# Moving the lag transposes to a shared PSUM bank, giving the gather its own, and keeping masked scores in PSUM, in the spectral stage of a decoder layer

## The chip, the cores and the metric

The kernel runs on one core of one Trainium2 chip. The metric is device time in microseconds (us) of that core. The engines are named as the profile names them: PE (TensorE matmul), PEld (its weight loads), DVE (VectorE), ACT (ScalarE), POOL (GpSimd) and SP (SyncE, which here only issues transfers).

## The reference, cut to what matters

The input is 32 sequences of 64 tokens by 512 features. Three blocks follow one another; the change is in the second and third.

```python
x = x + attn_block(layernorm(x))      # quantised weights, low-rank additions
# second block: Q = layernorm(x), K = V = ctx, 8 heads
corr = ifft(fft(q) * conj(fft(k))).real        # per head, over the 64 positions
w, idx = top_k(corr.transpose(0, 1, 3, 2), 8)  # 8 best lags for each feature
w = softmax(w)
for i in range(8):
    g = minimum(idx[:, :, None, :, i] + pos, L - 1)
    out = out + w[..., i] * take_along_axis(v, g)   # clamped shift of v
x = x + out
# third block: top-1 routed low-rank experts
logits = einsum('bsd,ed->bse', layernorm(x), route_w)
topk_v, topk_idx = top_k(logits, 1)
wh = one_hot(topk_idx) * topk_v [..., None] * einsum('bsd,erd->bser', h, A)
x = x + einsum('bser,eor->bso', wh, Bw)
```

## The kernel before, in words

The 2,048 tokens are 16 tiles (`TT`) of 128 tokens, two sequences each. A long dense part (attention and feed-forward, three matmul passes for each product) fills most of the time. The spectral stage, where the change is, runs after it as a software pipeline. `slots` counts v from 1 to 18, and in slot v four tiles are in work: tile v at stage 0 (correlation and its best lags), tile v-1 at stage 1 (lag weights applied), tile v-2 at stage 2 (third layer norm, router) and tile v-3 at stage 3 (expert product, result). The letter t below is always a tile. Tile 0's stage 0 is done inside the last dense group.

Every engine works through a list that is written out by hand: `piece` in each engine's block. Nothing is reordered, so an instruction that waits on a semaphore holds back all that stands behind it on its engine. The lists for slot v are:

- PE: `pe_kc`(v), `pe_q`(v), `pe_lags`(v-1), `pe_expert`(v-3), `pe_kn`(v), `pe_cyclic`(v-1), `pe_negacyclic`(v-1), `pe_corr`(v), `pe_turn_h`(v-2), `pe_route`(v-2), `pe_gather`(v-1) twice, `pe_turn_wh`(v-2).
- ACT: copies of kc(v), lags(v-1), kn(v), then xh3(v-2), wns(v-1), x3t(v-2), xq(v+1), the two exponentials of `act_exp`(v), and wht(v-2) (`act_expert`).
- DVE: `dve_weigh`(v-1), `dve_stats`(v-2), `dve_product`(v), `dve_rstd`(v-2), `dve_cyclic`(v-1), `dve_final`(v-3), `dve_top`(v), `dve_sum`(v), `dve_route`(v-2), `dve_mark`(v), `dve_x3`(v-1).
- POOL: `pool_pow`(v-2), `pool_negacyclic`(v-1), `pool_divide`(v).
- SP: `sp_ctx`(v) loads the context tile, `sp_store`(v-3) writes the result.

The tensor `ps` holds the eight PSUM banks. The stage uses CORR (0), LAGS (1), QW (2 and 3), MISC (4), ROUTE (5) and KW (6 and 7). LAGS is used twice for each tile: the four transposes of the lag weights `wl` (line 843) are written there and ACT copies them to `wts` (line 865); later `pe_gather` (line 896) sums the tile's output in the same bank and `dve_x3` (line 905) reads it. MISC holds the transposes of the normalised rows (line 913, copied at line 920) and the expert product (line 965, read by `dve_final`, line 977).

The router's choice is made on DVE in `dve_route`: largest logit `mx` (line 939), logits masked by their priority `sc` (line 942), its maximum `m2` (line 945), the weight `rw` (line 947), and the weighted rows `wh` (line 953). All of `mx`, `sc`, `m2` and `rw` are in SBUF.

Of the kernel before, what the change touches and what calls it, by code (L numbers as in the profile page):

```python
# [13 lines left out]
P = 128  # L14
# [83 lines left out]
def build(nc, x, ctx_in, codes, scale_nat, scale_rows, lora_attn, lora_h, lora_ft, lora_down_b,  # L98
# [91 lines left out]
    x3t = two("x3t")  # L190
    mx, sc, m2, rw = two("mx", (8,)), two("sc", (E,)), two("m2", (8,)), two("rw", (E,))
    wh, wht = two("wh", (P,)), two("wht", (P,))
# [5 lines left out]

    CORR, LAGS, QW, MISC, ROUTE, KW = 0, 1, 2, 4, 5, 6

# [434 lines left out]
    top_done, less_done, topd_done = sem("top_done"), sem("less_done"), sem("topd_done")  # L635
    marked, exp_done, summed, divided = sem("marked"), sem("exp_done"), sem("summed"), sem("divided")
    weighed, lag_turned, lag_copied = sem("weighed"), sem("lag_turned"), sem("lag_copied")
    wc_ready, wn_ready, wn_copied = sem("wc_ready"), sem("wn_ready"), sem("wn_copied")
# [71 lines left out]
    def pe_q(pe, t, b):  # L710
        pe.wait_ge(xq_done, t + 1)
        if t == 0:
            pe.wait_ge(kn_copied, 1)
        elif t == 1:
            pe.wait_ge(hmul_done, 2 * NG * NCH)
        else:
            pe.wait_ge(pcyc, t - 1)
        by_sequence(pe, q_bank(t), SPEC, xq[:, b]).then_inc(q_ready, 1)

    def pe_kc(pe, t, b, h):  # L720
        pe.wait_ge(ctx_in_s[b], 16 * h + 16)
        if t == 0:
            pe.wait_ge(const_in, 48)
            pe.wait_ge(folded, PER * NG)
        elif t == 1:
            pe.wait_ge(prod, 1)
        else:
            pe.wait_ge(wn_copied, t - 1)
        by_sequence(pe, KW, KCYC, ctx[:, b]).then_inc(kc_ready, 1)
# [45 lines left out]
    def dve_top(dve, t, b):  # L775

        corr = ps[:, CORR].rearrange("p (r l) -> p r l", l=L)
        dve.wait_ge(corr_ready, t + 1)
        if real(2 * (t - 1)):
            dve.wait_ge(exp_done, 2 * (t - 1))  # L780
# [18 lines left out]

    def act_exp(act, t, b):  # L800
        act.wait_ge(topd_done, t + 1)
        flat = topd[:, b].rearrange("p r k -> p (r k)")
        nc.scalar.activation(flat, flat, ACT.Exp).then_inc(exp_done, 1)
        act.wait_ge(less_done, t + 1)
        if real(t - 1):
            act.wait_ge(divided, t - 1)
        nc.scalar.activation(ex[:, b], cd[:, b], ACT.Exp).then_inc(exp_done, 1)

    def dve_sum(dve, t, b):
        dve.wait_ge(exp_done, 2 * t + 1)  # L810
        if real(t - 1):
            dve.wait_ge(divided, t - 1)
        nc.vector.tensor_reduce(zs[:, b], topd[:, b], AX.X, ALU.add).then_inc(summed, 1)
        dve.wait_ge(summed, 2 * t + 1)
        nc.vector.reciprocal(rz[:, b], zs[:, b]).then_inc(summed, 1)

    def pool_divide(pool, t, b):
        pool.wait_ge(exp_done, 2 * t + 2)
        pool.wait_ge(summed, 2 * t + 2)
# [14 lines left out]
    def pe_lags(pe, t, b):  # L834

        pe.wait_ge(weighed, t + 1)
        if t == 0:
            pe.wait_ge(added, 4 * NCH * NG)
        if real(t):
            pe.wait_ge(x3_done, t)  # L840
        for j in range(KT):
            ch = slice(j * P, (j + 1) * P)
            mm = nc.tensor.transpose(ps[:, LAGS, ch], wl[:, b, ch], eye[:])  # L843
        mm.then_inc(lag_turned, 1)
# [15 lines left out]
    def act_lags(act, t, b):  # L860
        act.wait_ge(lag_turned, t + 1)
        if real(t - 1):
            act.wait_ge(wc_ready, t - 1)
            act.wait_ge(wn_ready, t - 1)
        nc.scalar.copy(wts[:, b], ps[:, LAGS]).then_inc(lag_copied, 1)

# [20 lines left out]
    def pe_gather(pe, t, b, k):  # L887

        if k == 0:
            pe.wait_ge(lag_copied, t + 1)  # L890
            pe.wait_ge(pcyc, t + 1)
        else:
            pe.wait_ge(pneg, 2 * t + 2)
        mat, src = ((OUT, pc), (OUT_N, pn))[k]
        for s in range(2):
            mm = nc.tensor.matmul(ps[s * L:(s + 1) * L, LAGS], spec[:, mat, 0:L], src[:, b, s],
                                  start=(k == 0), stop=(k == 1))
# [3 lines left out]
    def dve_x3(dve, t, b):  # L901
        dve.wait_ge(gathered, t + 1)
        if real(t - 1):
            dve.wait_ge(fin_done, t - 1)
        nc.vector.tensor_tensor(x3[:, b], tile_of(acc, t), ps[:, LAGS], ALU.add).then_inc(x3_done, 1)

    def pe_turn_h(pe, t, b):
        pe.wait_ge(xh3_done, t + 1)
        if real(t):
            pe.wait_ge(fin_done, t)  # L910
        for j in range(KT):
# [20 lines left out]
    def dve_route(dve, t, b):  # L932

        logits = ps[:, ROUTE, P:P + E]
        n = 4 * t
        dve.wait_ge(routed_in, t + 1)
        if real(4 * (t - 1)):
# [3 lines left out]
        dve.wait_ge(prio_set, E)  # L941
        nc.vector.scalar_tensor_tensor(out=sc[:, b], in0=logits, scalar=mx[:, b, 0:1], in1=prio[:],
                                       op0=ALU.is_equal, op1=ALU.mult).then_inc(route, 1)
        dve.wait_ge(route, n + 2)
        nc.vector.max(m2[:, b], sc[:, b]).then_inc(route, 1)
        dve.wait_ge(route, n + 3)
        nc.vector.scalar_tensor_tensor(out=rw[:, b], in0=sc[:, b], scalar=m2[:, b, 0:1],
                                       in1=mx[:, b, 0:1].to_broadcast([P, E]), op0=ALU.is_equal,
# [13 lines left out]
    def pe_expert(pe, t, b):  # L962
        pe.wait_ge(wh_copied, t + 1)
        pe.wait_ge(h_copied, t + 1)
        nc.tensor.matmul(ps[:, MISC], wht[:, b], eb[:], start=True, stop=True).then_inc(expert, 1)  # L965
# [18 lines left out]

    def slots(e, piece, first=1):


        for v in range(first, TT + DEEP):
            def at(stage):

                t = v - stage
                return (t, t % 2, t // 2) if 0 <= t < TT else None
            piece(at)
# [6 lines left out]
    with nc.Block() as block:  # L1000

        @block.sync
        def _(sp):
# [35 lines left out]
            def piece(at):  # L1039
                if a := at(0):  # L1040
                    sp_ctx(sp, a[0], a[1])
                if a := at(3):
                    sp_store(sp, a[0], a[1])
            slots(sp, piece, 0)
            for b in range(2):
# [3 lines left out]
        def _(pool):  # L1049
# [37 lines left out]
            def piece(at):  # L1087
                if a := at(2):
                    pool_pow(pool, *a[:2])
                if a := at(1):  # L1090
                    pool_negacyclic(pool, *a[:2])
                if a := at(0):
                    pool_divide(pool, *a[:2])
# [3 lines left out]
        def _(act):  # L1097
# [20 lines left out]
            def body(g, gp, m, ahead):  # L1118
                for c in range(NCH):
# [19 lines left out]
                    else:  # L1139
# [12 lines left out]
            pairs(act, body)  # L1152
            act_exp(act, 0, 0)
            act.wait_ge(added, 4 * NCH * NG)

            def piece(at):
                if a := at(0):
# [3 lines left out]
                if a := at(0):  # L1161
                    act_kn(act, *a[:2])
# [4 lines left out]
                if a := at(2):  # L1167
                    act_turn_h(act, *a[:2])
                if a := at(-1):
                    act_normalise_x2(act, *a[:2])  # L1170
                if a := at(0):
                    act_exp(act, *a[:2])
# [5 lines left out]
        def _(dve):  # L1178
# [72 lines left out]
            def piece(at):  # L1251
                if a := at(1):
                    dve_weigh(dve, *a[:2])
                if a := at(2):
                    dve_stats(dve, *a[:2])
                if a := at(0):
                    dve_product(dve, *a[:2])
# [4 lines left out]
                if a := at(3):  # L1262
                    dve_final(dve, *a)
                if a := at(0):
                    dve_top(dve, *a[:2])
                    dve_sum(dve, *a[:2])
                if a := at(2):
                    dve_route(dve, *a[:2])
                if a := at(0):
                    dve_mark(dve, *a[:2])  # L1270
# [5 lines left out]
        def _(pe):  # L1276
# [59 lines left out]
            def piece(at):  # L1336
                if a := at(0):
                    pe_kc(pe, *a)
                    pe_q(pe, *a[:2])
# [4 lines left out]
                if a := at(0):  # L1344
                    pe_kn(pe, *a[:2])
                if a := at(1):
                    pe_cyclic(pe, *a[:2])
                    pe_negacyclic(pe, *a[:2])
                if a := at(0):
                    pe_corr(pe, *a[:2])  # L1350
                if a := at(2):
                    pe_turn_h(pe, *a[:2])
                    pe_route(pe, *a[:2])
                if a := at(1):
                    pe_gather(pe, *a[:2], 0)
                    pe_gather(pe, *a[:2], 1)
                if a := at(2):
# [60 lines left out]
```

## Time and profile before

| what | value |
|---|---|
| median of 3 runs | 934.58 us (934.45 to 938.98) |
| profiled execution, its own time | 935.97 us |
| its span in the profile | 934.2 us |
| mean granted TensorE clock | 0.97 of full speed |
| PE busy | 827.9 us (89%) |
| DVE busy | 567.6 us (61%) |
| ACT busy | 393.4 us (42%) |
| POOL busy | 205.2 us (22%) |

The profile is of one execution. The span goes from its first recorded instruction to its last, and 1.77 us of the execution's own time lie outside it. Busy shares are averages over the dense part and the spectral stage, which have different limits. The spectral slots begin near 691 us.

### The profile page before, as it was taken

Reading aid. Unit: us, or ns where it says so; the run is one execution under the profiler, and the core shown is the slowest. Engines: PE = TensorE matmul, PEld = TensorE weight load, DVE = VectorE, ACT = ScalarE, POOL = GpSimd, SP = SyncE. Lnnn points to the kernel's source line nnn. Section 1 sums busy time; section 2 is a strip of 40 time slices with the busy share of each in tenths; the row PEclk is TensorE's granted clock in tenths of the full one; section 3 lists DMA queues with packets and bytes.
Section 4 is the critical chain, followed back from the end, with each engine's and each line's share of the span. In section 5 each row is a group of like instructions: output and inputs, shape, how many; then the busy total and the mean of one; then the engine's idle time right before and its main releaser. Section 6 shows DMA issues by size and latency. Waiting matters only on the chain. (4 is left out here: it accounts for less than half of the span.)

```text
span 934.2 us, 10840 instructions
## 1 busy us (share of the span) xinstructions
PE 827.9 (89%) x3548; PEld 574.4 (61%) x3548; DVE 567.6 (61%) x1327; ACT 393.4 (42%) x675; POOL 205.2 (22%) x187
## 2 busy tenths in 40 slices
PE   2577769899999999999999999999968888888875
PEld 0233357677777777777777777787744434444432
DVE  3777556665456456456456456423467788787783
ACT  3666545544344344444443443211214444544431
POOL 2000001122222222222222222222113323223221
PEclk9799989999999999999999999999979999999997
DMA  5422111211111111111112111010000101101100
GB/s 157 127 71 78 45 51 31 69 49 50 45 49 49 46 47 50 46 39 58 46 38 61 46 38 45 1 66 1 11 1 12 45 24 46 46 24 46 39 19 34
DMA packets 26551, 43.06 MB, mean 46 GB/s; under 512 B 4368, under 2 KB 6576, under 8 KB 26496
## 3 DMA queue, kind: packets, MB, share of 16 engines
q1 hardware_dynamic: 26496, 42.37, 14.7%
q8 instruction: 29, 0.48, 0.2%
q14 instruction: 26, 0.21, 0.1%
HBM read 38.16 MB, written 4.19 MB: 45 GB/s over the span
## 5 line engine op out<-in xcount | busy, mean ns | idle before, releaser
L478 PE MATMUL ps<-x_hi,w_hi 128*128 128x512 f32 x448 | 189.9, 424 | 2.4 <-DVE x_lo L526 2.4
L480 PE MATMUL ps<-x_hi,w_lo 128*128 128x512 f32 x448 | 175.4, 392 | 0.0
L479 PE MATMUL ps<-x_lo,w_hi 128*128 128x512 f32 x448 | 175.1, 391 | 0.0
L602 DVE TENSOR_TENSOR acc<-acc,ps 128x512 f32<-128x512 f32 x112 | 75.7, 685 | 78.8 <-PE ps L480 78.8
L365 POOL TENSOR_TENSOR w_lo<-wt,w_hi 128x512 fp32r<-128x512 f32 x42 | 54.7, 1303 | 274.7 <-ACT w_hi L360 274.7
L593 POOL TENSOR_TENSOR h_lo<-hf,h_hi 128x512 fp32r<-128x512 f32 x56 | 72.1, 1287 | 177.7 <-ACT h_hi L588 177.4
L478 PEld LDWEIGHTS ps<-x_hi,w_hi 128*128 128x128 f32 x448 | 84.3, 188 | 30.2 <-issue 13.9
L581 DVE TENSOR_TENSOR hf<-hf,ps 128x512 f32<-128x512 f32 x56 | 38.4, 687 | 101.1 <-PE ps L480 101.1
L479 PEld LDWEIGHTS ps<-x_lo,w_hi 128*128 128x128 f32 x448 | 84.4, 188 | 25.2 <-issue 8.7
L480 PEld LDWEIGHTS ps<-x_hi,w_lo 128*128 128x128 f32 x448 | 84.4, 188 | 18.0
L575 ACT ACTIVATE hf<-ps 128x512 f32<-128x512 f32 x56 | 33.5, 597 | 143.7 <-PE ps L480 143.7
L478 PE MATMUL ps<-w_hi,h_hi 128*128 128x512 f32 x224 | 88.3, 394 | 4.1 <-DVE acc L602 4.1
L588 ACT CAST h_hi<-hf 128x512 fp32r<-128x512 f32 x56 | 34.7, 620 | 129.0 <-DVE hf L581 128.9
L479 PE MATMUL ps<-w_lo,h_hi 128*128 128x512 f32 x224 | 88.1, 393 | 0.0
L480 PE MATMUL ps<-w_hi,h_lo 128*128 128x512 f32 x224 | 88.0, 393 | 0.0
L453 PE MATMUL ps<-w,wt 128*128 128x512 f32 x96 | 49.1, 659 | 16.1 <-DVE wt L305 9.7
L885 POOL TENSOR_TENSOR pn<-wns,kn 128x512 f32<-128x512 f32 x32 | 40.0, 1270 | 73.8 <-ACT wns L871 73.8
L284 DVE SCALAR_TENSOR_TENSOR piece_c<-piece_c,piece_a 128x512 f32<-128x512 f32 x58 | 41.1, 709 | 22.2 <-ACT piece_c L273 18.4
L287 DVE SCALAR_TENSOR_TENSOR piece_d<-piece_d,piece_c 128x512 f32<-128x512 f32 x58 | 52.9, 912 | 2.0
L280 DVE SCALAR_TENSOR_TENSOR piece_a<-piece_a,piece_b 128x512 f32<-128x512 f32 x58 | 47.5, 819 | 10.7 <-ACT piece_b L267 10.1
L478 PEld LDWEIGHTS ps<-w_hi,h_hi 128*128 128x128 f32 x224 | 42.6, 190 | 13.4 <-issue 4.5
L351 DVE TENSOR_TENSOR wt<-wt,ps 128x512 f32<-128x512 f32 x42 | 28.7, 682 | 35.6 <-PE ps L320 35.6
(120 smaller groups left out, 1378.4 us busy)
## 6 DMA issues: line engine op xcount, KB each, us to landing
codes_sb<-in_codes SPq DMA_DIRECT2D x58, 256.0 KB, 2.6
scale_sb<-in_scale_rows SPq DMA_DIRECT2D x92, 128.0 KB, 2.9
acc<-in_x SPq DMA_DIRECT2D x4, 1024.0 KB, 5.8
ctx<-in_ctx SPq DMA_DIRECT2D x16, 256.0 KB, 2.6
out<-fin SPq DMA_DIRECT2D x16, 256.0 KB, 2.0
lft<-in_lora_ft SPq DMA_DIRECT2D x56, 16.0 KB, 1.9
spec<-in_spectral SPq DMA_DIRECT2D x1, 448.0 KB, 3.3
rt<-in_router SPq DMA_DIRECT2D x1, 272.0 KB, 3.6
```

Source lines behind the costliest of these rows:

```text
L280: nc.vector.scalar_tensor_tensor(out=piece_a[:, b], in0=piece_a[:, b], scalar=KA, in1=piece_b[:, b], op0=ALU.add, op1=ALU.min).then_inc(mi ...
L284: nc.vector.scalar_tensor_tensor(out=piece_c[:, b], in0=piece_c[:, b], scalar=-SHIFT, in1=piece_a[:, b], op0=ALU.add, op1=ALU.min).then_in ...
L287: nc.vector.scalar_tensor_tensor(out=piece_d[:, b], in0=piece_d[:, b], scalar=KD, in1=piece_c[:, b], op0=ALU.add, op1=ALU.max).then_inc(mi ...
L365: nc.gpsimd.tensor_tensor(w_lo[gp][:, k], wt[:, b], w_hi[gp][:, k].bitcast(F32), ALU.subtract).then_inc(lo_done, 1)
L453: mm = nc.tensor.matmul(ps[:, kt, :], wt[:, u % 2, kt * P:(kt + 1) * P], w3[:, o], start=(u == KT), stop=False)
L478: nc.tensor.matmul(bank, hi, rhs_hi, start=start, stop=False)
L479: nc.tensor.matmul(bank, hi, rhs_lo, start=False, stop=False)
L480: return nc.tensor.matmul(bank, lo, rhs_hi, start=False, stop=stop)
L581: nc.vector.tensor_tensor(hf[:, i], hf[:, i], ps[:, 2 * i + 1], ALU.mult).then_inc(hmul_done, 1)
L593: nc.gpsimd.tensor_tensor(h_lo[:, c % 2, i], hf[:, i], h_hi[:, c % 2, i].bitcast(F32), ALU.subtract).then_inc(hlo_done, 1)
L602: nc.vector.tensor_tensor(tile, tile, ps[:, 4 + s % 2], ALU.add).then_inc(added, 1)
L885: nc.gpsimd.tensor_tensor(pn[:, b, s], wns[:, b, s], kn[:, b, s], ALU.mult).then_inc(pneg, 1)
```

## The change

The order of work on PE, ACT, DVE and POOL stays as it was. What differs:

- `pe_lags` writes its transposes to MISC and not to the bank that was LAGS. It no longer waits for `x3_done` of the tile before, and waits for `h_copied` t-1. `act_lags` reads MISC.
- `pe_expert`, which also writes MISC and stands right behind `pe_lags` on PE, waits for `lag_copied` (of the same slot) and no longer for `h_copied`.
- `pe_gather` has bank 1, now GATHER, for itself; its first part waits for `x3_done` t and no longer for `lag_copied`.
- `sc` lies in the ROUTE bank of PSUM and not in SBUF.
- `sp_ctx` stands at stage -1: in slot v the load of tile v+1 is asked for, ahead of the store.
- `act_exp` is two functions with a semaphore each (`top_exp`, `exp_done`), called one behind the other. `slots` begins at 0 and each piece states its first tile; some pieces are named one by one. The waits of `pe_q` and `pe_kc` are written with other cases for t = 0, which are not reached (t = 0 and t = 1 have lines of their own, t > 1 is as before).

```diff
@@ -196,7 +196,7 @@
     ps = st.enter_context(nc.psum_tensor("ps", [P, 8, CH], F32))
 
 
-    CORR, LAGS, QW, MISC, ROUTE, KW = 0, 1, 2, 4, 5, 6
+    CORR, GATHER, QW, MISC, ROUTE, KW = 0, 1, 2, 4, 5, 6
 
 
     started = sem("started")
...
@@ -797,17 +802,19 @@
             mm = nc.vector.match_replace(rows(mark, b)[:, r], top[:, b, r], corr[:, r], MARK)
         mm.then_inc(marked, 1)
 
-    def act_exp(act, t, b):
+    def act_exp_top(act, t, b):
         act.wait_ge(topd_done, t + 1)
         flat = topd[:, b].rearrange("p r k -> p (r k)")
-        nc.scalar.activation(flat, flat, ACT.Exp).then_inc(exp_done, 1)
+        nc.scalar.activation(flat, flat, ACT.Exp).then_inc(top_exp, 1)
+
+    def act_exp(act, t, b):
         act.wait_ge(less_done, t + 1)
         if real(t - 1):
             act.wait_ge(divided, t - 1)
         nc.scalar.activation(ex[:, b], cd[:, b], ACT.Exp).then_inc(exp_done, 1)
 
     def dve_sum(dve, t, b):
-        dve.wait_ge(exp_done, 2 * t + 1)
+        dve.wait_ge(top_exp, t + 1)
         if real(t - 1):
             dve.wait_ge(divided, t - 1)
         nc.vector.tensor_reduce(zs[:, b], topd[:, b], AX.X, ALU.add).then_inc(summed, 1)
...
@@ -836,11 +843,11 @@
         pe.wait_ge(weighed, t + 1)
         if t == 0:
             pe.wait_ge(added, 4 * NCH * NG)
-        if real(t):
-            pe.wait_ge(x3_done, t)
+        if real(t - 1):
+            pe.wait_ge(h_copied, t - 1)
         for j in range(KT):
             ch = slice(j * P, (j + 1) * P)
-            mm = nc.tensor.transpose(ps[:, LAGS, ch], wl[:, b, ch], eye[:])
+            mm = nc.tensor.transpose(ps[:, MISC, ch], wl[:, b, ch], eye[:])
         mm.then_inc(lag_turned, 1)
 
     def pe_cyclic(pe, t, b):
...
@@ -862,7 +869,7 @@
         if real(t - 1):
             act.wait_ge(wc_ready, t - 1)
             act.wait_ge(wn_ready, t - 1)
-        nc.scalar.copy(wts[:, b], ps[:, LAGS]).then_inc(lag_copied, 1)
+        nc.scalar.copy(wts[:, b], ps[:, MISC]).then_inc(lag_copied, 1)
 
     def act_negacyclic(act, t, b):
         act.wait_ge(wn_ready, t + 1)
...
@@ -887,13 +894,14 @@
     def pe_gather(pe, t, b, k):
 
         if k == 0:
-            pe.wait_ge(lag_copied, t + 1)
             pe.wait_ge(pcyc, t + 1)
+            if real(t):
+                pe.wait_ge(x3_done, t)
         else:
             pe.wait_ge(pneg, 2 * t + 2)
         mat, src = ((OUT, pc), (OUT_N, pn))[k]
         for s in range(2):
-            mm = nc.tensor.matmul(ps[s * L:(s + 1) * L, LAGS], spec[:, mat, 0:L], src[:, b, s],
+            mm = nc.tensor.matmul(ps[s * L:(s + 1) * L, GATHER], spec[:, mat, 0:L], src[:, b, s],
                                   start=(k == 0), stop=(k == 1))
         if k == 1:
             mm.then_inc(gathered, 1)
...
@@ -902,12 +910,12 @@
         dve.wait_ge(gathered, t + 1)
         if real(t - 1):
             dve.wait_ge(fin_done, t - 1)
-        nc.vector.tensor_tensor(x3[:, b], tile_of(acc, t), ps[:, LAGS], ALU.add).then_inc(x3_done, 1)
+        nc.vector.tensor_tensor(x3[:, b], tile_of(acc, t), ps[:, GATHER], ALU.add).then_inc(x3_done, 1)
 
     def pe_turn_h(pe, t, b):
         pe.wait_ge(xh3_done, t + 1)
-        if real(t):
-            pe.wait_ge(fin_done, t)
+        if real(t + 0):
+            pe.wait_ge(fin_done, t + 0)
         for j in range(KT):
             ch = slice(j * P, (j + 1) * P)
             mm = nc.tensor.transpose(ps[:, MISC, ch], xh3[:, b, ch], eye[:])
...
@@ -932,6 +940,7 @@
     def dve_route(dve, t, b):
 
         logits = ps[:, ROUTE, P:P + E]
+        sc = ps[:, ROUTE, 3 * P:3 * P + E]
         n = 4 * t
         dve.wait_ge(routed_in, t + 1)
         if real(4 * (t - 1)):
...
@@ -939,12 +948,12 @@
         nc.vector.max(mx[:, b], logits).then_inc(route, 1)
         dve.wait_ge(route, n + 1)
         dve.wait_ge(prio_set, E)
-        nc.vector.scalar_tensor_tensor(out=sc[:, b], in0=logits, scalar=mx[:, b, 0:1], in1=prio[:],
+        nc.vector.scalar_tensor_tensor(out=sc, in0=logits, scalar=mx[:, b, 0:1], in1=prio[:],
                                        op0=ALU.is_equal, op1=ALU.mult).then_inc(route, 1)
         dve.wait_ge(route, n + 2)
-        nc.vector.max(m2[:, b], sc[:, b]).then_inc(route, 1)
+        nc.vector.max(m2[:, b], sc).then_inc(route, 1)
         dve.wait_ge(route, n + 3)
-        nc.vector.scalar_tensor_tensor(out=rw[:, b], in0=sc[:, b], scalar=m2[:, b, 0:1],
+        nc.vector.scalar_tensor_tensor(out=rw[:, b], in0=sc, scalar=m2[:, b, 0:1],
                                        in1=mx[:, b, 0:1].to_broadcast([P, E]), op0=ALU.is_equal,
                                        op1=ALU.mult).then_inc(route, 1)
         dve.wait_ge(route, n + 4)
...
@@ -961,7 +970,7 @@
 
     def pe_expert(pe, t, b):
         pe.wait_ge(wh_copied, t + 1)
-        pe.wait_ge(h_copied, t + 1)
+        pe.wait_ge(lag_copied, min(t + 3, TT))
         nc.tensor.matmul(ps[:, MISC], wht[:, b], eb[:], start=True, stop=True).then_inc(expert, 1)
 
     def act_expert(act, t, b):
...
@@ -982,14 +991,13 @@
 
     DEEP = 3
 
-    def slots(e, piece, first=1):
-
-
-        for v in range(first, TT + DEEP):
-            def at(stage):
+    def slots(e, piece):
+
+        for v in range(TT + DEEP):
+            def at(stage, first=0):
 
                 t = v - stage
-                return (t, t % 2, t // 2) if 0 <= t < TT else None
+                return (t, t % 2, t // 2) if first <= t < TT else None
             piece(at)
 
     LEAD = ATT + PER
...
@@ -1037,11 +1045,13 @@
                 sp.dma_start(dst[:], src).then_inc(const_in, 16)
 
             def piece(at):
-                if a := at(0):
+                if a := at(-1, 2):
                     sp_ctx(sp, a[0], a[1])
                 if a := at(3):
                     sp_store(sp, a[0], a[1])
-            slots(sp, piece, 0)
+            for t in range(2):
+                sp_ctx(sp, t, t)
+            slots(sp, piece)
             for b in range(2):
                 sp.wait_ge(out_s[b], 16 * TT // 2)
 
```

## Rows read from the trace of the kernel before

**Rows 1.** Window of one slot: width, busy (instructions) of PE, PEld, DVE, ACT, POOL, then granted clock.

```profile
723.00:737.00 14.00, 12.10 (x65) 6.12 (x63) 11.39 (x45) 6.77 (x10) 4.10 (x4) 1.00 0.11 38
```

**Rows 2.** Timeline of one slot (start us, us, engine line), its ring of waits.

```profile
724.33 0.66 PE L843 MATMUL ps<-eye,wl 128*128 128x128 f32 x4 [0.54 <-DVE wl L831]
...
724.83 1.02 PE L965 MATMUL ps<-eb,wht 128*128 128x512 f32 x2
...
725.03 0.59 ACT L865 COPY wts<-ps 128x512 f32<-128x512 f32 x1 [1.03 <-PE ps L843]
...
725.78 1.13 PE L700 MATMUL ps<-ctx,spec 64*128 64x512 f32 x4
...
726.96 1.01 ACT L745 COPY kn<-ps 128x1024 f32<-128x1024 f32 x1 [1.34 <-PE ps L700]
...
729.13 2.00 PE L767 MATMUL ps<-spec,pp 128*128 128x64 f32 x16
...
731.16 1.15 DVE L782 MAX8 top<-ps 128x8 f32<-128x64 f32 x8 [1.53 <-PE ps L767]
...
734.25 1.04 POOL L822 TENSOR_TENSOR en<-ex,rz 128x512 f32<-128x512 f32 x1 [1.42 <-ACT ex L807]
734.28 1.03 PE L896 MATMUL ps<-pn,spec 128*64 128x512 f32 x4
...
734.41 0.90 DVE L947 SCALAR_TENSOR_TENSOR rw<-sc,m,mx 128x8 f32<-128x8 f32 x1
735.35 0.29 DVE L953 TENSOR_TENSOR wh<-ps,rw 128x128 f32<-128x128 f32 x1
...
735.69 0.33 PE L960 MATMUL ps<-eye,wh 128*128 128x128 f32 x1 [0.39 <-DVE wh L953]
...
735.95 1.13 PE L700 MATMUL ps<-ctx,spec 64*128 64x512 f32 x4
...
736.91 1.02 PE L700 MATMUL ps<-xq,spec 64*128 64x512 f32 x4
...
737.74 0.69 DVE L831 SCALAR_TENSOR_TENSOR wl<-mark,en 128x512 f32<-128x512 f32 x1
...
738.48 0.66 PE L843 MATMUL ps<-eye,wl 128*128 128x128 f32 x4 [0.54 <-DVE wl L831]
```

**Rows 3.** Timeline of the last slots: router steps with POOL idle, and an expert product that waits.

```profile
916.99 0.23 DVE L942 SCALAR_TENSOR_TENSOR sc<-ps,mx,prio 128x8 f32<-128x8 f32 x1
...
917.45 0.23 DVE L947 SCALAR_TENSOR_TENSOR rw<-sc,m,mx 128x8 f32<-128x8 f32 x1
...
917.71 0.29 DVE L953 TENSOR_TENSOR wh<-ps,rw 128x128 f32<-128x128 f32 x1
...
918.90 0.27 ACT L971 COPY wht<-ps 128x128 f32<-128x128 f32 x1 [3.41 <-PE ps L960]
...
919.22 1.13 PE L965 MATMUL ps<-eb,wht 128*128 128x512 f32 x2 [0.35 <-ACT wht L971]
```

**Rows 4.** Line 947 over the whole span (duration ns min/median/max, first and last start).

```profile
L947 DVE SCALAR_TENSOR_TENSOR rw<-sc,m,mx x16: 225/891/953, 720.3 to 927.5; 128x8 f32<-128x8 f32 x16
```

**Rows 5.** Timelines of the dense part and of slot 1: DVE beside a working POOL.

```profile
254.61 0.69 DVE L602 TENSOR_TENSOR acc<-acc,ps 128x512 f32<-128x512 f32 x1 [0.60 <-PE ps L480]
...
254.74 1.28 POOL L593 TENSOR_TENSOR h_lo<-hf,h_hi 128x512 fp32r<-128x512 f32 x1 [6.44 <-ACT h_hi L588]
...
255.22 1.36 DVE L280 SCALAR_TENSOR_TENSOR piece_a<-piece_a,piece_b 128x512 f32<-128x512 f32 x1
...
708.40 1.04 POOL L822 TENSOR_TENSOR en<-ex,rz 128x512 f32<-128x512 f32 x1 [1.42 <-ACT ex L807]
...
708.57 0.22 DVE L797 MATCH_REPLACE8 mark<-top,ps 128x64 f32<-128x64 f32 x1
```

**Rows 6.** SP's issue of a context load, and the page's time from issue to landing.

```profile
730.10 0.38 SPq L694 DMA_DIRECT2D ctx<-in_ctx  x1
...
ctx<-in_ctx SPq DMA_DIRECT2D x16, 256.0 KB, 2.6
```

More of the change, by code:

```diff
@@ L190, in build @@
     x3t = two("x3t")
-    mx, sc, m2, rw = two("mx", (8,)), two("sc", (E,)), two("m2", (8,)), two("rw", (E,))
+    mx, m2, rw = two("mx", (8,)), two("m2", (8,)), two("rw", (E,))
     wh, wht = two("wh", (P,)), two("wht", (P,))
@@ L636, in build @@
     marked, exp_done, summed, divided = sem("marked"), sem("exp_done"), sem("summed"), sem("divided")
+    top_exp = sem("top_exp")
     weighed, lag_turned, lag_copied = sem("weighed"), sem("lag_turned"), sem("lag_copied")
@@ L715, in pe_q @@
             pe.wait_ge(hmul_done, 2 * NG * NCH)
+        elif t > 1:
+            pe.wait_ge(pcyc, t - 1)
         else:
-            pe.wait_ge(pcyc, t - 1)
+            pe.wait_ge(prod, t)
         by_sequence(pe, q_bank(t), SPEC, xq[:, b]).then_inc(q_ready, 1)
@@ L726, in pe_kc @@
             pe.wait_ge(prod, 1)
+        elif t > 1:
+            pe.wait_ge(wn_copied, t - 1)
         else:
-            pe.wait_ge(wn_copied, t - 1)
+            pe.wait_ge(kn_copied, t)
         by_sequence(pe, KW, KCYC, ctx[:, b]).then_inc(kc_ready, 1)
@@ L778, in dve_top @@
         dve.wait_ge(corr_ready, t + 1)
-        if real(2 * (t - 1)):
-            dve.wait_ge(exp_done, 2 * (t - 1))
+        if real(t - 1):
+            dve.wait_ge(exp_done, t - 1)
         for r in range(8):
@@ L817, in pool_divide @@
     def pool_divide(pool, t, b):
-        pool.wait_ge(exp_done, 2 * t + 2)
+        pool.wait_ge(exp_done, t + 1)
         pool.wait_ge(summed, 2 * t + 2)
@@ L838, in pe_lags @@
             pe.wait_ge(added, 4 * NCH * NG)
-        if real(t):
-            pe.wait_ge(x3_done, t)
+        if real(t - 1):
+            pe.wait_ge(h_copied, t - 1)
         for j in range(KT):
             ch = slice(j * P, (j + 1) * P)
-            mm = nc.tensor.transpose(ps[:, LAGS, ch], wl[:, b, ch], eye[:])
+            mm = nc.tensor.transpose(ps[:, MISC, ch], wl[:, b, ch], eye[:])
         mm.then_inc(lag_turned, 1)
@@ L1091, in piece @@
                     pool_negacyclic(pool, *a[:2])
-                if a := at(0):
+                if a := at(0, 1):
                     pool_divide(pool, *a[:2])
@@ L1152, in _ @@
             pairs(act, body)
+            act_exp_top(act, 0, 0)
             act_exp(act, 0, 0)
@@ L1156, in piece @@
             def piece(at):
-                if a := at(0):
+                if a := at(0, 1):
                     act_kc(act, *a[:2])
@@ L1160, in piece @@
                     act_lags(act, *a[:2])
-                if a := at(0):
+                if a := at(0, 1):
                     act_kn(act, *a[:2])
@@ L1168, in piece @@
                     act_turn_h(act, *a[:2])
-                if a := at(-1):
+                if a := at(-1, 2):
                     act_normalise_x2(act, *a[:2])
-                if a := at(0):
+                if a := at(0, 1):
+                    act_exp_top(act, *a[:2])
+                if a := at(0, 1):
                     act_exp(act, *a[:2])
@@ L1255, in piece @@
                     dve_stats(dve, *a[:2])
-                if a := at(0):
+                if a := at(0, 1):
                     dve_product(dve, *a[:2])
@@ L1263, in piece @@
                     dve_final(dve, *a)
-                if a := at(0):
+                if a := at(0, 1):
                     dve_top(dve, *a[:2])
+                if a := at(0, 1):
                     dve_sum(dve, *a[:2])
@@ L1268, in piece @@
                     dve_route(dve, *a[:2])
-                if a := at(0):
+                if a := at(0, 1):
                     dve_mark(dve, *a[:2])
@@ L1336, in piece @@
             def piece(at):
-                if a := at(0):
+                if a := at(0, 1):
                     pe_kc(pe, *a)
+                if a := at(0, 1):
                     pe_q(pe, *a[:2])
@@ L1343, in piece @@
                     pe_expert(pe, *a[:2])
-                if a := at(0):
+                if a := at(0, 1):
                     pe_kn(pe, *a[:2])
@@ L1347, in piece @@
                     pe_cyclic(pe, *a[:2])
+                if a := at(1):
                     pe_negacyclic(pe, *a[:2])
-                if a := at(0):
+                if a := at(0, 1):
                     pe_corr(pe, *a[:2])
@@ L1352, in piece @@
                     pe_turn_h(pe, *a[:2])
+                if a := at(2):
                     pe_route(pe, *a[:2])
@@ L1355, in piece @@
                     pe_gather(pe, *a[:2], 0)
+                if a := at(1):
                     pe_gather(pe, *a[:2], 1)
```

## The prediction

> **What bounds the kernel now.** The page's busy shares cannot tell, since they mix the dense part with the spectral stage, and the diff touches the latter alone. So I went to the window of one slot: PE is busy 12.10 of 14.00 us and DVE 11.39, both with holes, at a granted clock of 1.00, that is 2.4 GHz [rows 1]. No engine is full; a ring of waits sets the pace. The timeline of one slot shows it. The lag transposes start at 724.33 and again at 738.48, a period of 14.15 us [rows 2]. Going back from the second: it waited 0.54 us for the DVE multiply `wl` (line 831, 737.74). DVE works without a gap from `top` (731.16), through the exponent inputs, the router (lines 939 to 953), `mark` and `x3`, to `wl`. `top` waited for PE's correlation (729.13). On PE that stands behind two spectra of the lag weights, the second of which needs the copy of `kn` out of the shared bank pair (726.96, waited 1.34 us for PE), and this stands behind the `kn` matmuls (725.78), behind the expert product (724.83), behind the lag transposes (724.33) [rows 2]. The ring is closed, with no slack in it:
>
> - transposes to expert 0.50, expert to `kn` 0.95, `kn` to its copy 1.18, copy to correlation 2.17, correlation to `top` 2.03, `top` to `wl` 6.58, `wl` to transposes 0.74: 14.15 us [rows 2].
>
> Whatever is put on this ring lengthens every slot, and whatever is off it costs nothing.
>
> **The expert's new wait (added, on the ring).** PE's order is transposes, expert, `kn`. The expert product now waits for the copy of the lags out of MISC, which runs on ACT from 725.03 for 0.59 us, to 725.62 [rows 2]. A product released by an ACT copy starts 0.05 us behind its end (918.90 + 0.27 against 919.22) and its pair takes 1.13 us there, where the unreleased pair takes 1.02 [rows 2, 3]. So the expert starts at about 725.67 and ends at 726.80; `kn` starts 0.07 before the expert's end, as now (725.85 against 725.78), hence at 726.73 and not 725.78 [rows 2]. That is +0.95 us; were the weight load hidden as before it would be +0.84. Queued behind it are `kn`, both lag spectra and the correlation, and for them ACT's copy of `kn` and DVE's `top`: all on the ring. It happens where a slot has both transposes and an expert product, v = 3 to 16: 14 slots. In slot 16 nothing of stage 0 is left, but the lag spectra of the last tile still stand behind the expert product, so it counts too. 14 x 0.95 = **+13.3 us** (11.8 by the lower end).
>
> **Scores in PSUM (a stall removed, on the ring).** `rw` takes 0.90 us in the steady slot and 0.23 in the drain [rows 2, 3]. It starts at 734.41, while POOL's `en` runs from 734.25 to 735.29, and ends at 735.31: it ran as long as POOL did. It has two SBUF tensors as inputs, `sc` and `mx`. The dense part shows the same in one place: beside a POOL multiply from 254.74 to 256.02, a DVE operation on two SBUF tensors lasts 1.36 us, and one on an SBUF tensor and PSUM keeps its 0.69 [rows 5]. With `sc` in PSUM `rw` becomes one of the second kind. From its start to that of `wh` passes 0.94 us now and 0.26 in the drain [rows 2, 3], so it saves 0.68 us. The median of its 16 is 891 ns and its minimum 225 [rows 4]; the two in slots 16 and 17 have no `en` beside them, which leaves slots 2 to 15: 14 x 0.68 = **-9.5 us**. Here the Trainium skill ("SBUF — State Buffer", section on SBUF's two separate sides) says that DVE with two SBUF inputs and GpSimd exclude each other for a whole instruction. By it the saving would be the same.
>
> Does the ring pass all of it on? `wh` and the first of `mark` now run beside `en`. `wh` reads PSUM and one SBUF tensor, and a match-and-replace beside POOL's `en` took 0.22 in slot 1 [rows 5]; if `mark` had to wait for `en`'s end instead, 0.42 of the 0.68 would be lost. `x3` needs the gather, which ends at 735.31 [rows 2], and would start at 736.46. PE must have `q` out of the way: `q` ends at 737.93 now, and the transpose of `wh` ahead of it waited 0.39 us for DVE [rows 2], so PE comes forward by nearly 0.4 to 737.55 or so, before the new end of `wl` at 738.43 - 0.68 = 737.75. The saving passes whole, and 0.2 us more would not.
>
> **The price of PSUM as `sc`'s home.** One instruction writes it and two read it. Reading: the same operation in the same shape takes 0.23 us with PSUM as input (line 942) and 0.23 with SBUF (line 947, drain) [rows 3]. No row shows DVE writing PSUM. Below, I take 0 (a gain is excluded as the steps wait for one another); above, a whole further 0.23 us a slot, 3.2 us in 14. The nearest row is the equal pair, so I take 0.
>
> The page "VectorE: DVE Perf Modes" of the Trainium skill (section on the TRN2 errata) gives a fixed part of 58 cycles from SBUF and 120 from PSUM at 0.96 GHz. By it two reads would add, as an estimate, 0.13 us a slot, 1.8 us in all, and the sum would be +5.6; the equal pair above speaks against it.
>
> **The other edits, each 0.** The transposes lose a wait for `x3_done`: `x3` stands ahead of `wl` on DVE, so it was met when `wl` was. Their new wait (`h_copied`, a tile copied in the slot before) and the gather's (`x3_done` of the tile before, done a slot ago) are met long before. The gather loses a wait for the lag copy, which was done 8 us earlier. The context load is issued on SP at 730.10 and lands 2.6 us later, at 732.7, and PE wants it at 735.95 [rows 2, 6]: it had 3.2 us to spare, and one slot more changes nothing. On SP it is now ahead of the store in the slot's list, but its own wait is for `kn` of the tile whose buffer it takes (726.91 at the latest), before the store's result exists, so it holds up no store. Without that cover it would cost at most the landing, 2.6 us, once. `act_exp` in two parts and the new `slots` issue the same instructions in the same order.
>
> **The sum.** 13.3 - 9.5 = +3.8 us, a slot of 14.42 against 14.15. The profiled execution took 935.97 us (span 934.2, 1.77 outside), so this one would take 939.8. The median shown lies 1.4 below the profiled time, hence **938.4 us**, +0.4%. Half a per cent, 4.7 us, is about what a measurement of this kernel can tell from no change.
>
> **Rivals.**
> - *PSUM accesses cost DVE a fixed extra.* For: nothing in the trace shows a DVE write to PSUM. Against: the equal pair. It decides from 0.06 us a slot (0.9 us in 14); at 0.23 the time is 934.6 + 3.8 + 3.2 = 941.6. The skill's errata table named above is this rival with 940.2, as an estimate. Chance 0.17.
> - *`rw` is not released,* because `mx` and the pointer scalar `m2` are still in SBUF, or `mark` stalls in its place: the change doesn't do there what it can. +13.3 for `rw`, 934.6 + 13.3 = 947.9; for `mark`, 3.8 + 14 x 0.42, 944.3. Against: `acc<-acc,ps` unhurt beside POOL [rows 5]. Chance 0.08.
> - *The expert's wait is absorbed (the other side).* It would be so if `kn` did not set the correlation: then only the saving stays, 934.6 - 9.5 = 925.1. It decides from where the wait costs less than 0.35 us a slot (0.68 less 4.7/14). For: PE has holes of some 2 us in each slot. Against: ACT waited 1.34 us for `kn`, and every hole is itself a wait on the ring. Chance 0.07.
> - *The clock.* The new hole of 0.7 us a slot lowers TensorE's clock to its other level, 1.2 GHz, for part of each slot. For: PE would be busy 12.10 of 14.42 us and not of 14.15, with one more hole. Against: the clock is 1.00 with holes of 0.54, 0.39 and more in the slot already [rows 1, 2]. A correlation at half the clock costs some 2 us more; in 2 of the 14 slots, 4 us and 942.4. Chance 0.05.
>
> **How the numbers follow.** The forecast has 0.63, and its own range is 936.8 (lower end of the wait) to 940. Of it I put 0.57 within half a per cent and 0.06 beyond. Faster has only the absorbed wait, 0.07. The same: 0.57, and 0.03 from a small PSUM price or one slot's clock, 0.60. Slower is the rest, 0.33. The range goes from 935.0 to 942.5: it takes in the PSUM bound and the clock case and leaves out the two far ones, and a little on each side.
>
> **What would show it.** In the profile after: expert product behind the ACT copy of the lags in each slot, with PE idle about 0.7 us; `rw` at 0.23 beside `en`; `kn` some 2.4 us behind the start of the transposes, not 1.45; transposes every 14.4 us; context loads one slot sooner with no one's wait changed. It is wrong if `rw` stays near 0.9, if `sc` or `m2` grow, or if the start of `kn` moves by less.

## The result, and the profile after

The changed kernel took 940.07 us (median of 12 runs, 938.94 to 942.76) beside 934.52 us (median of 12) for the kernel before, measured beside it. The ratio is 1.0056, with a 95% interval of 1.0043 to 1.0069: a little slower, by 5.2 us (5.5 between the medians), small but clear of no change. The profiled execution took 940.61 us (span 938.8), 4.64 more than that of before.

The timeline of one slot of the changed kernel, the counterpart of [rows 2] (start us, us, engine line, operation; line numbers have moved by 1 to 9):

```profile
722.91 0.66 PE L850 MATMUL ps<-eye,wl 128*128 128x128 f32 x4 [0.33 <-DVE wl L838]
...
723.60 0.59 ACT L872 COPY wts<-ps 128x512 f32<-128x512 f32 x1 [0.82 <-PE ps L850]
...
724.33 1.10 PE L974 MATMUL ps<-eb,wht 128*128 128x512 f32 x2 [0.77 <-ACT wts L872]
...
725.36 1.13 PE L701 MATMUL ps<-ctx,spec 64*128 64x512 f32 x4
...
726.53 1.01 ACT L750 COPY kn<-ps 128x1024 f32<-128x1024 f32 x1 [2.35 <-PE ps L701]
...
728.70 2.00 PE L772 MATMUL ps<-spec,pp 128*128 128x64 f32 x16
...
730.74 1.15 DVE L787 MAX8 top<-ps 128x8 f32<-128x64 f32 x8 [1.53 <-PE ps L772]
...
733.52 0.23 DVE L951 SCALAR_TENSOR_TENSOR ps<-ps,mx,prio 128x8 f32<-128x8 f32 x1
...
733.82 1.04 POOL L829 TENSOR_TENSOR en<-ex,rz 128x512 f32<-128x512 f32 x1 [1.42 <-ACT ex L814]
...
734.00 0.23 DVE L956 SCALAR_TENSOR_TENSOR rw<-ps,m,mx 128x8 f32<-128x8 f32 x1
734.26 0.29 DVE L962 TENSOR_TENSOR wh<-ps,rw 128x128 f32<-128x128 f32 x1
...
736.65 0.68 DVE L838 SCALAR_TENSOR_TENSOR wl<-mark,en 128x512 f32<-128x512 f32 x1
...
737.39 0.66 PE L850 MATMUL ps<-eye,wl 128*128 128x128 f32 x4 [0.33 <-DVE wl L838]
```

Both effects are to be seen. `rw` runs 0.23 us in the middle of POOL's `en`, where it had lasted until `en` ended. And PE, done with the transposes, waits 0.77 us for ACT's copy before the expert product, so `kn` starts 2.45 us behind the transposes and not 1.45 [rows 2]. `top` to `wl` has become 5.91 us from 6.58. The period is 14.48 us in this slot (14.50 in most others), and was 14.15 (14.14 in most).

Where the 4.64 us went, from the starts of the transposes in the two traces:

| stretch | before | after | difference |
|---|---|---|---|
| span's start to the transposes of slot 1 (dense part, not changed) | 697.90 | 697.15 | -0.75 |
| slot 1 to slot 2 | 12.93 | 12.92 | -0.01 |
| slot 2 to slot 3 (only `rw` acts) | 13.50 | 12.84 | -0.66 |
| slot 3 to slot 16, 13 periods | 183.91 | 188.68 | +4.77 |
| slot 16's transposes to the end of the execution (935.97 and 940.61) | 27.73 | 29.02 | +1.29 |

The first row differs from one execution to the next. Of the 13 periods, 12 are 0.35 longer (4.2), and one of 14.75 in the changed kernel against one of 14.20 in the kernel before makes up the rest.

In slot 16 the clock matters. First a window, then PE's timeline there, of the changed kernel (the columns of the window are those of [rows 1], then DMA share and GB/s):

```profile
909.00:924.00 15.00, 10.85 (x38) 4.28 (x36) 7.29 (x30) 3.28 (x6) 3.09 (x4) 0.77 0.05 17
```

```profile
911.59 0.90 PE L850 MATMUL ps<-eye,wl 128*128 128x128 f32 x4 [2.25 <-DVE wl L838]
913.26 2.05 PE L974 MATMUL ps<-eb,wht 128*128 128x512 f32 x2 [0.77 <-ACT wts L872]
915.24 3.68 PE L701 MATMUL ps<-wts,spec 64*128 64x512 f32 x8
```

and of the kernel before:

```profile
905.00:920.00 15.00, 10.21 (x40) 4.35 (x38) 8.95 (x36) 3.52 (x6) 3.09 (x4) 0.89 0.05 19
```

```profile
908.24 0.66 PE L843 MATMUL ps<-eye,wl 128*128 128x128 f32 x4 [2.46 <-DVE wl L831]
908.73 1.49 PE L965 MATMUL ps<-eb,wht 128*128 128x512 f32 x2
910.15 3.17 PE L700 MATMUL ps<-wts,spec 64*128 64x512 f32 x8
```

PE was idle for 2.25 us ahead of those transposes (2.46 before), and then for 0.77 more. The clock fell to its lower level ahead of that second hole, within the transposes (0.90 us where they take 0.66): from 911.9 to 918.6 its granted clock was 0.50, that is 1.2 GHz, and the expert product took 2.05 us where it takes 1.10. In the kernel before, the clock fell there too, for about half as long (0.50 from 909.2 to 912.5). In the slots between, the clock of the changed kernel stayed at 1.00 in spite of the new hole (700.3 to 911.8).

### The profile page after: what moved, and what is told of

Its sections match the earlier page's. It is cut to its first block and busy times, and to the rows that moved or that the text cites. A ratio compares the mean times of both kernels' runs of the same rounds, so it can differ in the third digit from the quotient of the medians.

```text
span 938.8 us, 10838 instructions
## 1 busy us (share of the span) xinstructions
PE 830.3 (88%) x3548; PEld 574.4 (61%) x3548; DVE 558.8 (60%) x1327; ACT 393.6 (42%) x675; POOL 205.7 (22%) x187
## 5 line engine op out<-in xcount | busy, mean ns | idle before, releaser
L478 PEld LDWEIGHTS ps<-x_hi,w_hi 128*128 128x128 f32 x448 | 84.4, 188 | 29.9 <-issue 13.6
L280 DVE SCALAR_TENSOR_TENSOR piece_a<-piece_a,piece_b 128x512 f32<-128x512 f32 x58 | 47.9, 826 | 14.2 <-ACT piece_b L267 13.6
```

The lines of the kernel that those rows point to most:

```text
L280: nc.vector.scalar_tensor_tensor(out=piece_a[:, b], in0=piece_a[:, b], scalar=KA, in1=piece_b[:, b], op0=ALU.add, op1=ALU.min).then_inc(mi ...
L478: nc.tensor.matmul(bank, hi, rhs_hi, start=start, stop=False)
```

## The experiments

All ratios are to the kernel before, run beside each experiment on the same chip; its median was 934.05 to 935.21 us. The theory: a ring of waits (transposes, expert product, `kn`, its copy, spectra, correlation, `top` to `wl`, transposes) sets the slot; the change takes 0.68 us from the ring at `rw` and adds 1.0 at the expert product. The rivals: the bank move costs in another way (a shared bank by itself), the scores' home matters by itself, the early load disturbs.

**One part each: the scores, the banks.**

```diff
 # sc_only: the kernel before, and
+        sc = ps[:, ROUTE, 3 * P:3 * P + E]
-        ... out=sc[:, b] ...   max(m2[:, b], sc[:, b])   ... in0=sc[:, b] ...
+        ... out=sc ...         max(m2[:, b], sc)         ... in0=sc ...
 # banks_only: the changed kernel with exactly these lines taken back
```

> The kernel before with one part of the change: the masked scores in the ROUTE bank of PSUM. If the stall of rw beside POOL's en is what the change removes, rw takes 0.23 us in every slot, the period of the lag transposes falls from 14.15 to 13.48 us (0.67 less), and over 14 slots the time falls by 9.4 us to about 925.1 (ratio 0.990). If instead PE is the limit at once behind the stall, the period falls by less than 0.5 us. If the scores' place made no difference, the ratio is 1.000.

> The changed kernel with the masked scores back in SBUF, so banks, waits and the early context load are as changed. If the expert product's wait for the lag copy is on the ring of waits, kn starts 2.45 us behind the lag transposes (1.45 before), the period is 15.15 us, and the time rises by 14 x 1.0 = 14 us and a little for the clock of the last slots: about 549 over 535 in the last three digits, that is 948.5 to 949.5 (ratio 1.015). If that wait were hidden and the changed kernel were slow for another cause, the period would stay near 14.15.

`sc_only` took 924.91 us against 935.21, ratio 0.9883 (0.9855 to 0.9910); `banks_only` 950.17, ratio 1.0153 (1.0121 to 1.0184). The periods are 13.49 and 15.14 us: 0.65 less and 1.00 more than 14.14, together the 0.35 of the whole change. In logarithms -1.18% and +1.52% make +0.34%, where the whole change measures +0.56% (0.43 to 0.69); the intervals allow it, and the periods are the closer evidence. The timeline of `sc_only`, and line 955 (`rw`) over the span of `banks_only` (duration ns min/median/max):

```profile
773.95 1.04 POOL L822 TENSOR_TENSOR en<-ex,rz 128x512 f32<-128x512 f32 x1 [1.42 <-ACT ex L807]
...
774.14 0.23 DVE L948 SCALAR_TENSOR_TENSOR rw<-ps,m,mx 128x8 f32<-128x8 f32 x1
...
777.53 0.66 PE L843 MATMUL ps<-eye,wl 128*128 128x128 f32 x4 [0.34 <-DVE wl L831]
778.02 1.02 PE L966 MATMUL ps<-eb,wht 128*128 128x512 f32 x2
```

```profile
L955 DVE SCALAR_TENSOR_TENSOR rw<-sc,m,mx x16: 225/891/940, 719.7 to 941.2; 128x8 f32<-128x8 f32 x16
```

The change is the sum of a gain and a loss of about the same size, each where the prediction put it.

**Is it two SBUF inputs, or the scores' home?** Here the other operand is in PSUM, the scores in SBUF:

```diff
 # mx_psum: the kernel before, and
+        mx = ps[:, ROUTE, 3 * P:3 * P + 8]
-        nc.vector.max(mx[:, b], logits)
+        nc.vector.max(mx, logits)
 # and mx[:, 0:1] for mx[:, b, 0:1] as pointer scalar and as in1 of rw; sc stays in SBUF
```

> The kernel before with the largest logit mx in PSUM and the masked scores left in SBUF: rw again has one SBUF tensor and one in PSUM, but the other way round. If two SBUF tensor inputs are what makes rw wait for POOL's en, rw takes 0.23 us and the time is that of the scores in PSUM, 925 (ratio 0.989), period 13.48. If it is the scores' own home that matters (their read behind a fresh write, or a port of that buffer), rw stays at 0.9 and the ratio is 1.000.

924.15 us against 934.05, ratio 0.9894 (0.9878 to 0.9910), period 13.50. `rw` with `sc` from SBUF and `mx` from PSUM, over the span:

```profile
L948 DVE SCALAR_TENSOR_TENSOR rw<-sc,m,ps x16: 222/223/224, 719.6 to 915.4; 128x8 f32<-128x8 f32 x16
```

All 16 are at 0.22: what counts here is that one of the two tensors isn't in SBUF, whichever it is. The pointer scalar `m2` stayed in SBUF and didn't matter. That agrees with the Trainium skill ("SBUF — State Buffer", section on SBUF's two separate sides), which has DVE with two SBUF inputs and GpSimd shut each other out for a whole instruction.

**The expert's wait taken off the ring.**

```diff
 # expert_later: the changed kernel, PE's list
-                    pe_expert(pe, *a[:2])     # at(3), ahead of pe_kn
                     pe_kn(pe, *a[:2])
+                    pe_expert(pe, *a[:2])     # at(3), behind pe_kn
 # oldbanks_later: the same move on sc_only (banks as before)
```

> The changed kernel with the expert product behind the kn matmuls in PE's list, not ahead of them. By the theory of the ring the lag copy (done 1.29 us behind the start of the transposes) is ready when the expert product's turn comes, at 1.54, so its wait is gone; kn starts at 0.58, its copy runs beside the expert product, and the correlation starts at about 4.4 us behind the transposes where the change has 5.79. Period 14.48 - 1.3 = 13.1 to 13.2 us, time 940 - 14 x 1.3 = about 921.5 (ratio 0.986). A rival: PE's own work becomes the limit ahead of the transposes, or DVE's final, which reads the expert product, comes late and holds top; then the period stays above 13.5. A second rival, that the change is slow because two users share one bank and not because of the wait's place, expects 14.4.

> The kernel before with the masked scores in PSUM and the expert product behind kn, the lag transposes and the gather still in one bank and the context load as before. The ring theory says that with this order the bank move is worth nothing in either direction: the same period as with the new banks in that order, 13.1 to 13.2 us, and about 921.5 (ratio 0.986). If the gather's own bank or the early load is worth something, this one is slower than the kernel with the new banks in that order by more than 0.2%.

`expert_later`: 926.97 us, ratio 0.9909 (0.9879 to 0.9939). `oldbanks_later`: 923.88 us, ratio 0.9876 (0.9848 to 0.9904). Both had been expected near 921.5. The period is 13.33 us in both. PE's timeline of `expert_later`, from the lag spectra of one slot to the expert product of the next:

```profile
766.55 1.99 PE L701 MATMUL ps<-wts,spec 64*128 64x512 f32 x8
...
768.47 2.00 PE L772 MATMUL ps<-spec,pp 128*128 128x64 f32 x16
...
777.18 0.66 PE L850 MATMUL ps<-eye,wl 128*128 128x128 f32 x4 [0.35 <-DVE wl L838]
...
777.76 1.13 PE L701 MATMUL ps<-ctx,spec 64*128 64x512 f32 x4
...
778.82 1.12 PE L974 MATMUL ps<-eb,wht 128*128 128x512 f32 x2
```

With the wait covered by `kn`, the changed kernel goes from 14.48 to 13.33: the wait's place was the loss, and a shared bank costs nothing in the period. My 13.1 to 13.2 was 0.15 too low: where the weights change between 64 and 128 rows, the first load starts with the first matmul and not ahead of it. Such a group lasts 1.12 or 1.13 us and not 1.02, and where the one behind it is of that kind too, that one starts 1.06 behind its start (777.76, 778.82) and not 0.96. In this order `kn`, the expert product and the first spectrum all follow such a change; in the order before, only `kn` of the three did. The two kernels differ by 3.1 us all the same (their intervals overlap), and so do the two profiled executions. Of these, 2.3 us are behind the transposes of slot 16: 26.8 us to the span's end with the new banks (924.2 - 897.36), 24.5 with the old (921.1 - 896.59). There no `kn` covers the wait, and TensorE's granted clock was 0.50 from 898.0 to 904.8, where with the old banks it was 1.00 throughout (885.0 to 908.0). Another 1.1 us lie between the transposes of slots 1 and 2 (14.02 us against 12.92), where no wait was changed: over all profiles that stretch took either 12.9 or 13.6 to 14.0 us, and it took longer where the clock stayed longer at its lower level.

**The last slot.** One expert product of the changed kernel moved behind the lag spectra, in slot 16 only:

```diff
 # tail_expert
-                if a := at(3):
+                if (a := at(3)) and a[0] != TT - 3:
                     pe_expert(pe, *a[:2])
 ...
                     pe_negacyclic(pe, *a[:2])
+                if (a := at(3)) and a[0] == TT - 3:
+                    pe_expert(pe, *a[:2])
```

> The changed kernel with one expert product moved: in slot 16, where stage 0 has no work left, it stands behind both lag spectra and not ahead of them. The periods stay at 14.48. In the changed kernel the way from the transposes of slot 16 to the copy of the second spectrum takes 7.4 us, with the granted clock at 0.5 and the expert product (2.05 us) in it. If the hole of 0.77 us behind the transposes alone lets the clock fall, the spectra still take 3.7 us at the low clock, 2.0 us are saved and the time is about 938 (ratio 1.0035). If the order keeps the clock up, 3.7 us are saved, 936.4 (1.002). If the tail is off the chain that ends last, nothing is saved, 940 (1.0056).

939.95 us, ratio 1.0069 (1.0054 to 1.0083): nothing saved, and not for the reason that I had given. The copy `wns` of the second lag spectrum came sooner: it began at 916.85, 2.1 us ahead of that in the changed kernel (918.97). Then, in the timeline and the chain of waits:

```profile
916.74 2.07 PE L974 MATMUL ps<-eb,wht 128*128 128x512 f32 x2
...
918.85 0.69 DVE L986 TENSOR_TENSOR fin<-x,ps 128x512 f32<-128x512 f32 x1 [2.47 <-PE ps L974]
...
919.68 0.63 PE L921 MATMUL ps<-eye,xh 128*128 128x128 f32 x4 [0.87 <-DVE fin L986]
```

```profile
917.94 2.49 POOL pn L892 x2
920.43 5.52 issue
```

`pn` is ready at 920.43 and nobody takes it up. The gather stands in PE's list behind the transposes of `xh3`, which wait for `fin`, which waits for the moved product. The tail has two chains of about the same length, and I had shortened one. The clock fell here as well, again within the transposes (0.82 us for 0.66) and ahead of the hole behind them, now 0.68 us.

**The order of the two waits.** In the changed kernel the product starts 0.14 us behind the copy's end (724.19 to 724.33) in all 14 slots, where I had taken 0.05; the 0.11 in the expectation below is too small. The trace has the wait that is written second as an instruction of PE's own (ns min/median/max, first and last start), here first of the changed kernel, then of `swap_waits`:

```profile
L973 PEldq EVENT_SEMAPHORE  x16: 51/51/51, 724.2 to 932.7; - x16
```

```profile
L973 PEldq EVENT_SEMAPHORE  x16: 51/51/51, 722.2 to 930.2; - x16
```

```diff
 # swap_waits (one execution), and the same kernel again in six, as swap_timed
-        pe.wait_ge(wh_copied, t + 1)
         pe.wait_ge(lag_copied, min(t + 3, TT))
+        pe.wait_ge(wh_copied, t + 1)
```

> The changed kernel with the two waits of the expert product in the other order: the lag copy first, the wht copy (met long before) second. In the changed kernel the product starts 0.11 us behind the end of the lag copy and not 0.05 as forecast, and the trace shows the wait for the lag copy as a step of PE's own of 51 ns. If the late wait costs those 51 ns because it stands second, the product now starts 0.05 to 0.07 behind the copy and the period is 14.43 us; if the gap belongs to any late copy, both stay (0.11 and 14.48).

> The changed kernel with the two waits of the expert product in the other order, now timed. The look before gave a period of 14.45 (14.51 as changed, hiccups counted in both) and, in slot 16, a granted clock that stayed up. From the periods alone 0.7 to 0.8 us are gained, 939.3 (ratio 1.0049 where the change has 1.0056); if the clock in slot 16 stays up in most executions as it did in that one, another 1.5 us, 937.8 (1.0035).

The 51 ns are there in both, but in the changed kernel they come behind the copy (724.2), and with the order swapped they are over before it. The product then starts 0.06 us behind the copy in `swap_waits` and 0.05 in `swap_timed`, and both profiles have a period of 14.42 to 14.44. In `swap_waits`:

```profile
766.18 0.58 ACT L872 COPY wts<-ps 128x512 f32<-128x512 f32 x1 [0.83 <-PE ps L850]
...
766.82 1.12 PE L974 MATMUL ps<-eb,wht 128*128 128x512 f32 x2 [0.68 <-ACT wts L872]
```

So the late wait is 0.07 us a slot cheaper when it stands first. The time doesn't show it: 940.25 us against 934.48, ratio 1.0070 (1.0049 to 1.0090), where 0.7 to 0.9 us less than the changed kernel were due. The interval is some 4 us wide. What the two profiled executions of this one kernel do show is slot 16, in PE's timeline of `swap_waits` and then of `swap_timed`:

```profile
911.37 1.12 PE L974 MATMUL ps<-eb,wht 128*128 128x512 f32 x2 [0.68 <-ACT wts L872]
912.42 1.99 PE L701 MATMUL ps<-wts,spec 64*128 64x512 f32 x8
```

```profile
912.76 2.08 PE L974 MATMUL ps<-eb,wht 128*128 128x512 f32 x2 [0.68 <-ACT wts L872]
914.76 3.34 PE L701 MATMUL ps<-wts,spec 64*128 64x512 f32 x8
```

The same list, the same holes (2.25 and 0.68 us), once at 2.4 GHz and once at 1.2. The executions took 937.35 and 940.34 us, and 2.1 of these 3.0 us lie behind the transposes of slot 16 (25.57 and 27.63 to the span's end).

Over all profiles the clock in slot 16 is not evenly spread. Of the six profiles with the new banks, where PE waits for the lag copy there, five had a long stretch at the lower level (as from 911.9 to 918.6 in the changed kernel), and one, `swap_waits`, had none. Of the six with the old banks, two (the kernel before and `ctx_only`) had one of half that length, and four had none behind those transposes until the spectra were done. So the execution matters, and the change may make a long stretch at the lower level more likely; why is not shown.

**The early context load alone.**

```diff
 # ctx_only: the kernel before, SP's list
-                if a := at(0):
+                if (a := at(-1)) and a[0] > 1:
                     sp_ctx(sp, a[0], a[1])
 ...
+            for t in range(2):
+                sp_ctx(sp, t, t)
```

> The kernel before with the context load asked for one slot sooner and nothing else. The load landed 3.2 us before PE wanted it, so the expectation is no change: ratio 1.000, within 0.3%, period 14.15 us, loads issued behind the store of the slot before. If the load now fell beside a transfer or a read that it hurts, the time rises.

934.40 us against 934.05, ratio 1.0001 (0.9988 to 1.0015), period 14.13. The loads stand behind the store of the slot before, one tile further on, and nobody's wait changed.

**A version that beats both.** The scores in PSUM, the old banks, and the expert product ahead of the transposes:

```diff
 # expert_first: sc_only, PE's list
+                if a := at(3):
+                    pe_expert(pe, *a[:2])
                 if a := at(1):
                     pe_lags(pe, *a[:2])
-                if a := at(3):
-                    pe_expert(pe, *a[:2])
```

> The kernel before with the masked scores in PSUM and the expert product ahead of the lag transposes (behind q), banks as before. The ring model counts: PE has only 0.34 us free ahead of the transposes, so the product (1.06 from start to the next) delays them by about 0.7, and the way from transposes to correlation falls from 4.8 to about 3.9 us. Period 13.3 us, as with the product behind kn (13.33), against 13.49 with the product where it was. In slot 16 the product fills the hole of 2.25 us ahead of the transposes, which saves 1 us once if the clock is up. Time about 922.5 (ratio 0.987 to 0.988). If the model is wrong about PE's room, the period is 13.5 or more.

920.81 us against 934.48, ratio 0.9854 (0.9839 to 0.9868), the lowest of all; the interval of `oldbanks_later` overlaps it, but its period, 13.33, is longer. PE's timeline of one period:

```profile
760.63 1.02 PE L700 MATMUL ps<-xq,spec 64*128 64x512 f32 x4
761.58 1.12 PE L966 MATMUL ps<-eb,wht 128*128 128x512 f32 x2
762.55 0.60 PE L843 MATMUL ps<-eye,wl 128*128 128x128 f32 x4
763.08 1.13 PE L700 MATMUL ps<-ctx,spec 64*128 64x512 f32 x4
764.23 2.26 PE L700 MATMUL ps<-wts,spec 64*128 64x512 f32 x8
766.42 2.00 PE L767 MATMUL ps<-spec,pp 128*128 128x64 f32 x16
```

The period is 13.13 us, 0.2 less than forecast: the product follows `q` in 0.95 us, not 1.06 (the weights of `q` had been loaded ahead), and the transposes and `kn` follow without a hole. The transposes no longer wait for DVE; PE is the limit from `q` to `kn`.

## Why the prediction was right, by its own steps

- **The ring.** Right. Each part of the change measured alone moved the period by what it takes from or puts on the ring (0.65 less, 1.00 more), and the two together by 0.35.
- **The expert's wait, +0.95 a slot.** Right in place, 0.05 short in size: `kn` moved by 1.00. The step that was mis-sized is "released 0.05 us behind its end": it was 0.14, of which the pair gave back 0.03 (1.10 us and not 1.13) and the copy 0.01. The row of 0.05 was of a product whose late wait stands first; here the late one stands second, and its own 51 ns come behind the copy. Swapping the two brought the 0.05 or 0.06 back in the trace.
- **`rw`, -0.68 a slot.** Right: 0.67 from `top` to `wl`, and PE did come forward enough (it was idle 0.33 us ahead of the transposes, 0.2 forecast). `mark` beside `en` kept its pace (0.21 us for each replace, as before).
- **PSUM as the scores' home, 0.** Right within 0.02 us: the write takes 0.23 us as before, the steps from `sc` to `m2` and on to `rw` start 0.27 and 0.21 us apart, where they were 0.26 and 0.20. The Trainium skill ("VectorE: DVE Perf Modes", section on the TRN2 errata) gives a fixed part that is 62 cycles larger from PSUM than from SBUF; by it two reads would make, as an estimate, 0.13 us, and these rows don't show it.
- **The other edits, 0.** Right for the load (ratio 1.0001). The split of the exponentials and the moved waits were not tried by themselves; of the period, 0.02 or 0.03 us a slot could be theirs.
- **The sum, +3.8.** The measured difference is 5.2 to 5.5 us. In the changed stage of the profile it is 5.4: -0.66 in slot 2, 4.8 in 13 periods where I had 3.5, and 1.29 behind the transposes of slot 16 where I had 0.95. Of the 1.3 us more in the periods, 0.7 are the 0.05 at the expert's wait, 0.1 is the saving at `rw` (0.67 and not 0.68), 0.2 the one late period, and some 0.3 stay unexplained. Behind the transposes of slot 16 the changed kernel lost 1.74 us up to the transposes of `xh3`, with the longer stretch at the lower clock in it, and got 0.46 back two slots later, where the clock was still up for them (0.66 us against 1.12). The clock had a place in the prediction only as a rival for the middle slots, where it stayed at 1.00, and belonged in the drain, where the holes are longest. That one kernel showed both levels in slot 16 makes it in part a matter of the execution.
- The half per cent that I gave 0.60 was passed by a hair: 1.0056, on the side that I gave 0.33, with the line at 1.005 inside the interval. The range held, by the margin that was there for other causes: the forecast's own ended at 940.

## What to carry to other kernels

Take a change apart on the ring of waits, not by busy shares: this one is a gain of 1.2% and a loss of 1.5% that hide each other, and the gain alone was to be had by moving the scores. When an operation moves to a shared buffer, look at what stands next in the same queue; a wait costs nothing behind other ready work and its full length in front of it. A DVE operation that takes longer than elsewhere and ends with the GpSimd operation beside it may be waiting for it; here putting one of its two SBUF inputs in PSUM freed it.

## What the runs showed of the hardware

- `rw`, a DVE operation with two SBUF tensors, waited for the end of the POOL operation beside it: 0.89 us for an operation of 0.22. With one of the two in PSUM, either one, it took 0.22 or 0.23.
- DVE wrote and read 8 columns of PSUM within 0.01 us of SBUF (0.23 us for the masking, 0.17 for the maximum that reads the scores); the maximum that writes `mx` took 0.15 us into PSUM and 0.13 into SBUF (`mx_psum`).
- A wait that is written second on a PE instruction is a step of its own of 51 ns. With the late wait there, the product started 0.14 us behind the copy; with it in the first place, 0.05 or 0.06.
- A change between weights of 64 and of 128 rows went with about 0.1 us more on PE: the pair or group behind the change lasts 1.12 or 1.13 us, where it lasts 1.02 with its weights loaded ahead.
- PE's granted clock in slot 16 differed between two executions of one kernel: the pair of expert matmuls took 1.12 us in one and 2.08 in the other. It fell behind holes of 2.25 us in some profiles and stayed up behind them in others.
